# A graph layer's first pass: edge weights applied at the eviction from PSUM instead of in the one-hot blocks

### What does this kernel compute?

```python
xn = _layernorm(x)
# graph layer, src, dst: (50000,), iw = edge_weight, ow = edge_weight_n2
h = (xn - mean(xn, 0)) * rsqrt(var(xn, 0) + EPS) * gamma + beta
feat_in  = h @ W_in + b_in
feat_out = h @ W_out + b_out
a_in  = segment_sum(feat_in[src] * iw[:, None], dst, num_segments=N)
a_out = segment_sum(feat_out[dst] * ow[:, None], src, num_segments=N)
xi = concatenate((a_in, a_out), 1) @ W_x2i + b_x2i
...                       # gates with h @ W_h2h
x = x + gnn + mixer(xn)
x = x + moe(_layernorm(x))
```

### Which lines change?

The broadcast carries the targets alone, VectorE's block is a plain one-hot block of ones, and ScalarE takes each group's rows out of PSUM in four instructions, each with the edges' weights as a scale per partition. In the branch for unsorted edges the copy of the weights is dropped as well.

```diff
-        bc_dram = nc.dram_tensor("edges_by_target", (2, EC * P), f32, kind="Internal").ap()
+        bc_dram = nc.dram_tensor("targets_in_order", (EC * P,), f32, kind="Internal").ap()
...
-        BC = [cut(RING, o, 2, QE) for o in (0, 2 * QE, 4 * QE)]
+        BC = [RING[:, o:o + QE] for o in (0, QE, 2 * QE)]
...
             sp.wait_ge(s_dflt, 1)
-            sp.wait_ge(s_ew, 16 * 6)
-            for a, plane in ((0, 1), (1, 3)):
-                sp.dma_start(bc_dram[a, 0:whole].rearrange("(b q r) -> q b r", b=3, q=P), EF[:, plane, 0:3, :]).then_inc(s_lin, 16)
-                sp.dma_start(bc_dram[a, whole:EC * P].rearrange("(q r) -> q r", r=P),
-                             EF[0:EC - 3 * P, plane, 3, :]).then_inc(s_lin, 16)
+            sp.dma_start(bc_dram[0:whole].rearrange("(b q r) -> q b r", b=3, q=P), EF[:, 1, 0:3, :]).then_inc(s_lin, 16)
+            sp.dma_start(bc_dram[whole:EC * P].rearrange("(q r) -> q r", r=P),
+                         EF[0:EC - 3 * P, 1, 3, :]).then_inc(s_lin, 16)
...
-                sp.dma_start(BC[i % 3], bc_dram[:, ds(g * QE, QE)].partition_broadcast(P)).then_inc(s_bc[i % 3], 16)
+                sp.dma_start(BC[i % 3], bc_dram[ds(g * QE, QE)].partition_broadcast(P)).then_inc(s_bc[i % 3], 16)
...
-                act.activation(rows[:, :, 1:C], ps[:, :, 1:C], ACT.Copy)
                 cols = (g * QC).with_bounds(min_val=0, max_val=EC - QC)
+                for j in range(QC):
+                    act.activation(rows[:, j, 1:C], ps[:, j, 1:C], ACT.Copy,
+                                   scale=R4[:, PL_WOUT, ds((cols + j).with_bounds(min_val=j, max_val=EC - QC + j), 1)])
                 act.activation(rows[:, :, 0:GW:C], R4[:, 0:2, ds(cols, QC)].rearrange("p w j -> p j w"),
                                ACT.Copy).then_inc(s_ev, 1)
...
-                v.scalar_tensor_tensor(OHT[i % 2], BC[i % 3][:, 0, :], target_no[:, i:i + 1], BC[i % 3][:, 1, :],
-                                       ALU.is_equal, ALU.mult).then_inc(s_oht, 1)
+                v.tensor_scalar(OHT[i % 2], BC[i % 3], target_no[:, i:i + 1], None, ALU.is_equal).then_inc(s_oht, 1)
```

More of the change, by code:

```diff
@@ L283, in gps_layer @@
         LINT = cut(F1, 0, EC, 4)
-        LINA = [F1[:, o:o + EC] for o in (1568, 1960)]
+        LINA = F1[:, 1568:1568 + EC]
         SREC = cut(F1, 2400, FS, 4)
@@ L529, in _ @@
             n_parts = [0]
-            sp.wait_ge(s_lin, 16 * 4)
+            sp.wait_ge(s_lin, 16 * 2)
             sp.wait_ge(s_go, 1)
@@ L663, in _ @@
                 gp.wait_ge(s_addr0, 1)
-                gp.wait_ge(s_lin, 16 * 4)
+                gp.wait_ge(s_lin, 16 * 2)
                 def scatter_turn(i):
@@ L684, in _ @@
                 moved.want(gp, 16)
[L685 to L689, removed]
+                st.link(gp, gp.tensor_copy(LINA, LINT[:, :, PL_DST]))
+                gp.dma_start(bc_dram.rearrange("(q r) -> q r", q=P), LINA).then_inc(s_moved, 16)
+                moved.want(gp, 16)
                 with nc.allow_non_contiguous_dma("records of four numbers"):
```

### What did one profiled run look like?

One profiled execution on the slowest core, in us unless ns is written; L12 is line 12 of the kernel. 1 busy time (PEld: TensorE's weight loads), 2 busy tenths in 40 slices (PEclk: granted clock), 3 DMA queues, 4 the chain that ended last, 5 costly groups with the idle time before them and its releaser, 6 DMA issues.

```text
span 1377.4 us, 28010 instructions
## 1 busy us (share of the span) xinstructions
PE 1196.2 (87%) x7147; PEld 987.1 (72%) x7147; DVE 649.6 (47%) x1472; ACT 559.9 (41%) x1467; POOL 856.4 (62%) x870
## 2 busy tenths in 40 slices
PE   2487888779898999978798899999999998999977
PEld 1355566567666676768798899999998776666655
DVE  5984235541343222264454455555544445544522
ACT  6343332332223334344454445465555643224312
POOL 4677777777777777777777777677777741101100
PEclk9999899889999999989999999999999999999989
DMA  5566666788887888577777788878864430100100
GB/s 150 170 210 208 205 209 229 228 286 257 305 308 240 268 280 279 184 253 245 245 240 221 240 256 267 247 254 266 264 206 124 134 93 20 39 20 20 39 20 17
DMA packets 121796, 266.52 MB, mean 193 GB/s; under 512 B 22563, under 2 KB 47017, under 8 KB 121641
## 3 DMA queue, kind: packets, MB, share of 16 engines
q1 hardware_dynamic: 82696, 160.40, 37.1%
q0 software_dynamic: 37632, 103.01, 22.5%
q10 hardware_dynamic: 1312, 1.31, 0.3%
HBM read 199.64 MB, written 65.01 MB: 192 GB/s over the span
## 4 chain that ended last, share of the span: by engine, by line
PE 34%; POOL 24%; issue 19%; DMA 11%; DVE 4%; ACT 3%; POOLq 3%; ACTq 2%; SPq 1%; DVEq 0%
POOL XROW L738 14%; PE low_banks L1264 9%; POOL rows_by_source L726 9%; PE bank L1040 7%; DMA XROW<-xn_rows,source_rows 5%; PE low_banks L1040 4%; DMA rows_by_source<-rings,places_by_source 4%; PE low_banks L1300 3%; PE low_banks L1291 3%; ACT rings L930 2%; POOLq L712 2%; PE bank L1219 1%; ACTq L440 1%; DMA rings<-edges_by_target 1%; DVE AGG_in L1444 1%
## 5 line engine op out<-in xcount | busy, mean ns | idle before, releaser
L738 POOL DMA_INDIRECT XROW<-xn_rows,source_rows x392 | 406.0, 1036 | 132.2 <-issue 103.8
L726 POOL DMA_INDIRECT rows_by_source<-rings,places_by_source x392 | 401.7, 1025 | 131.3 <-issue 112.1
L1264 PE MATMUL low_banks<-XROW,rings 128*128 x984 | 269.2, 421 | 59.8 <-ACT rings L908 31.1
L930 ACT ACTIVATE rings<-XROW,small 128x256 f32 x492 | 209.7, 496 | 243.9 <-POOLq L742 184.1
L1291 PE MATMUL low_banks<-rings 128*128 128x128 f32 x1968 | 245.7, 279 | 42.5 <-ACT rings L930 34.1
L1291 PEld LDWEIGHTS low_banks<-rings 128*128 128x128 f32 x1968 | 234.7, 194 | 53.4 <-issue 39.8
L906 ACT ACTIVATE rings<-low_banks x123 | 125.6, 1021 | 346.0 <-PE low_banks L1264 243.0
L1264 PEld LDWEIGHTS low_banks<-XROW,rings 128*128 128x128 f32 x984 | 192.5, 206 | 90.1 <-issue 64.3
L1300 PE MATMUL low_banks<-rings 128*128 128x128 f32 x1968 | 236.5, 276 | 0.0
L1300 PEld LDWEIGHTS low_banks<-rings 128*128 128x128 f32 x1968 | 229.2, 193 | 0.0
L1542 DVE SCALAR_TENSOR_TENSOR rings<-rings,target_no 128x512 f32<-128x512 f32 x123 | 92.2, 750 | 176.3 <-PE low_banks L1264 167.8
(11 more groups left out here) (329 smaller groups left out, 1331.6 us busy)
## 6 DMA issues: line engine op xcount, KB each, us to landing
rings<-rows_by_source SPq DMA_DIRECT2D x123, 514.0 KB
rings<-edges_by_target SPq DMA_DIRECT2D x123, 512.0 KB, 5.3
rows_by_source<-rings,places_by_source POOLq DMA_INDIRECT x392, 3.9
XROW<-xn_rows,source_rows POOLq DMA_INDIRECT x392
xn_rows<-XROW SPq DMA_DIRECT2D x5, 640.0 KB, 6.7
x_plus_mix_rows<-AGG_in SPq DMA_DIRECT2D x5, 640.0 KB, 8.7
h_parts_of_gates<-x_again SPq DMA_DIRECT2D x5, 640.0 KB, 5.4
x_again<-h_parts_of_gates SPq DMA_DIRECT2D x5, 640.0 KB
```

The costliest lines, as they stand in the source:

```text
L726: gp.indirect_dma_start(row_dram[:, :], On(ap=ADDR[:, k:k + 1], axis=0), GST[q % 4][:, j, :], None).then_inc(s_sc[q % 4], 16)
L738: gp.indirect_dma_start(GATH[q % 4][:, j, :], None, xn_dram[:, :], On(ap=SRCI[:, k:k + 1], axis=0)).then_inc(s_ga[q % 4], 16)
L930: last = act.activation(GW_ROWS[i % 2][:, j, :], GATHF[:, ds(at, C)], ACT.Copy, scale=RELW[:, i % 4, j:j + 1])
L1264: last = mm(low[:, ds((slot + (j * C + 1)).with_bounds(min_val=j * C + 1, max_val=1025 + j * C), C - 1)], OHT[i % 2][:, j * P:(j + 1) * P] ...
```

### What were the times without the change?

| what | value |
|---|---|
| median of 3 runs | 1382.42 us |
| profiled execution | 1379.16 us, span 1377.4 us |
| TensorE busy | 1196.2 us (87%) |
| GpSimd (POOL) busy | 856.4 us (62%) |
| VectorE (DVE) busy | 649.6 us (47%) |
| ScalarE (ACT) busy | 559.9 us (41%) |
| broadcast queue q1 | 160.40 MB, 37.1% of 16 engines |
| 300 to 400 us | POOL busy 76.42 us, TensorE 87.89 us, ACT 29.06 us, DMA share 0.89 |

### Did it help?

New time over old: 1.0056, so slower.

The changed kernel takes 1390.22 us (median of 8 runs, 1388.02 to 1399.22) against 1383.23 us for the kernel before (8 runs, 1379.93 to 1389.67): a ratio of 1.0056, 95% interval 1.0033 to 1.0080. It is slower, by about 7 us. The profiled execution took 1389.28 us, its span 1387.5 us; ScalarE is busy 627.3 us, VectorE 619.2 us, GpSimd 838.4 us.

The account below looks back on a forecast made before the run. The prediction took GpSimd's back-to-back scatters to bound the first pass, with the second pass untouched. From 1382 us it took 3 us for earlier blocks and added 2 us for eviction waits: 1381 us, range 1372 to 1394.

Parts of the forecast that it names:

- GpSimd sets the pace: First pass, about 52 to 580 us: GpSimd's 392 scatters, nearly back to back over 522.7 us, were taken as the limit.
- Most of the 118 us disappears: ScalarE's evictions, 0.96 us longer over 123 entries, add 118 us, mostly absorbed by its existing waits for GpSimd and TensorE.
- the 2 us on the path: Groups taking two entries: TensorE waits for the longer eviction in between, adding 2 us to the kernel's time.
- The eviction's own price: ScalarE's eviction: one copy of 1.022 us becomes four scaled ones, 4 x 0.496 = 1.98 us, 0.96 us more.
- The rival: First pass: ScalarE and TensorE together fall behind GpSimd, about 1397 us; slower by over 0.5% had chance 0.24.
- 103.0 us of waiting for free staging slots: ScalarE's existing wait for GpSimd itself; the added 118 us exceed it by 15 us.
- 3 us, in late blocks: First pass: halved broadcast and shorter VectorE operation feed TensorE earlier, winning a few late blocks, 3 us, at most 17.
- 17 us of the pass: GpSimd's scatter stretch: 522.7 us against 506 us of back-to-back issue leaves at most 17 us for anything else.

### Why was the prediction wrong?

**Main cause.** The forecast was 1381 us, most likely within 0.5% of the time before; measured is 1390.22 us, slower by 0.56%. The change makes the eviction from PSUM longer exactly where TensorE waits for it. Four scaled instructions take 1.57 us where one copy took 1.02 us, and where two entries share a group TensorE cannot go on before the eviction is done: its wait grew from 1.09 to 1.74 us. With the rest of the change kept and the single copy put back (rows left without weights) the kernel took 1377.69 us, a ratio of 0.9934 to the kernel before, where the whole change has 1.0056; with the four-instruction eviction alone put into the kernel before it took 1392.08 us, a ratio of 1.0063. In the traces the eviction costs 14.9 us at the last scatter, and the rest of the change gains 7.2 us.

**"GpSimd sets the pace" failed.** The prediction saw scatters almost back to back from 56.6 to 579.3 us and took GpSimd as the one limit of the pass. Back-to-back issue was true on the whole, but two engines were near the limit. From 100 to 470 us the scatters are the largest part of the chain of waits before, with 26.7%, and TensorE's entry work has 17.3%; from 470 us on TensorE's work is 77%, the scatters 3.3%. A wait added to TensorE there had no slack to go into.

**"Most of the 118 us disappears" was right, and the 2 us on the path were mis-sized.** The prediction named the place, groups with two entries, and priced it at 2 us. The last 26 entries show the price. Start-to-start spacings of their matmuls, read off the timelines of the three kernels and matched entry by entry:

| 25 spacings | before | changed | before, eviction in four |
|---|---|---|---|
| 9 where the next entry waits for the eviction just made | 4.28 to 4.32 us each, 38.6 in all | 4.94 to 5.07 us, 44.9 in all | 4.83 to 4.92 us, 43.7 in all |
| 3 others | 4.20, 3.77, 4.20 us | 5.89, 5.46, 5.88 us | 4.19, 3.77, 4.20 us |
| the other 13 | 2.91 to 4.20 us | the same within 0.01 us | the same within 0.08 us |
| sum | 93.97 us | 105.33 us | 99.14 us |

The nine waits cost 6.3 us in the changed kernel (44.9 - 38.6), and three more spacings, in which the granted clock fell (last section), 5.1 us; together 11.4 us (105.33 - 93.97), which turn a lead of 4.3 us on TensorE at 473 us into a lag of 7.0 us at the last entry. With the single copy and the rest of the change the 25 spacings add up to 93.97 us again, and their first entry starts at 469.91 us against 472.76 us: 2.9 us of the loss lie ahead of them. At the last scatter the eviction costs 14.9 us: 587.0 us against 572.1 us.

**The eviction's own price was set too high.** The prediction took 4 x 0.496 us and so 0.96 us more; measured are 1.57 us for the four and 0.55 us more, because one starts before the one ahead of it has ended (474 ns each, 1.57 us for four). To this come 0.11 us by which the eviction starts later (2.63 against 2.52 us behind the matmuls); with a scale that always lies at the same address it started at 2.53 us. The Trainium skill, "ScalarE: Activation LUTs", section "What ACT_TABLE_LOAD costs", gives 280 ns + 0.833 ns an element for an instruction with one operand read per partition and an overlap of 93 ns between neighbours. By the Trainium skill four of 255 elements are estimated at 4 x 492 - 3 x 93 = 1691 ns; the trace agrees in kind, with neighbours that overlap by 109 ns ((4 x 474 - 1570) / 3), and its 1.57 us is what counts. So the time was missed although the eviction grew less than forecast: the share of it that TensorE waits for was set too low.

**The rival had the direction, by the wrong way.** The prediction's way to a slower kernel, 1397 us, let the 118 us added on ScalarE run over its 103.0 us of waiting for free staging slots. Measured, the change adds 67.5 us of work (193.1 against 125.6 us). A run with the short eviction and 76.2 us of extra copies behind its signal took 1376.93 us, as fast as without them. Up to that much more work on ScalarE is free here; a later signal is not.

**The gain was there, larger than said, and it lies in the scatters.** The prediction put 3 us, in late blocks, down to broadcast and VectorE together, and held that a scatter costs GpSimd the same. With the single copy as eviction the last scatter starts 7.2 us earlier than before (572.1 against 579.3 us). The gain is VectorE's: with targets and weights both broadcast, and only the block made by the shorter operation, 572.0 us and 1378.28 us were measured. That operation took 504 ns instead of 750 ns. The Trainium skill, "VectorE: DVE Perf Modes", section "Mode 2×_2P — use both read ports for one tensor", says that an operation with one tensor source in SBUF can run at twice the rate even in fp32, and one with two cannot. The trace agrees in direction: the median is 486 ns and the fastest took 351 ns, where two sources took 750 ns.

The shorter block does not bring its 7 us by a wait of TensorE: the idle time put down to it is 15.6 us before and 17.0 us in the run with the full broadcast. What fell is the scatters' own time, here before and then with the full broadcast:

```profile
L726 POOL DMA_INDIRECT rows_by_source<-rings,places_by_source x392 | 401.7, 1025 | 131.3 <-issue 112.1
...
L724 POOL DMA_INDIRECT rows_by_source<-rings,places_by_source x392 | 393.7, 1004 | 133.2 <-issue 117.6
```

Their busy time falls by 8.0 us, and the idle time ahead of them does not. The median hides it, because only some scatters are long. On the timelines a scatter beside which VectorE does nothing takes at most 0.97 us in every one of the six kernels (151 such scatters before, 167 with the full broadcast). Those that run beside a block (151 and 129 of them) took together 17.5 us more than 0.96 us each before, and 6.8 us more with the shorter operation. The prediction reckoned with the median, 392 x 0.961 us, and so left 17 us of the pass for anything but back-to-back issue; the scatters' busy time lies 25 us above that product (401.7 - 376.7), so these were long scatters and not waits. Why a scatter is longer beside VectorE, no run here shows.

**The two do not add up.** The eviction in four put into the kernel before moves the last scatter by 9.2 us (588.5 - 579.3), the rest of the change by -7.2 us; together they give 7.7 us, not 2.0 us. Of the 5.7 us between, 5.1 us are in the three long spacings, which the kernel with the eviction in four does not have; one trace of each cannot tell whether every execution has them.

### What carries over to other kernels?

Idle time of an engine is slack only if nobody waits for the instruction that grows; ask of each longer instruction who is released by its signal, and how often that one is the last to come. Work that must be added to such an engine belongs behind the signal, where here 76 us of it cost nothing. Where two engines keep about the same pace, look at the chain of waits by stretches: the one that seems to set the pace of the whole may not set that of the end, where a loss is not made up. And read the mean of a repeated instruction beside its median: the scatters' median stood still here while their sum fell by 8 us.

### What was not expected of the hardware?

In the changed kernel's trace TensorE's granted clock falls three times from 470 us to the end of the pass, where it stays at 1.00 in the same work before. (Up to 470 us it has falls in both: the mean is 0.92 before and 0.93 after.) Stretches of that trace (first the stretch and its length, then busy time and instructions of TensorE, its weight loads, VectorE, ScalarE and GpSimd, the granted clock, the DMA share and GB/s):

```profile
476.00:482.00 6.00, 4.30 (x11) 3.33 (x12) 0.52 (x1) 1.71 (x6) 4.22 (x5) 0.72 0.62 184
488.00:494.00 6.00, 4.25 (x16) 3.05 (x15) 1.93 (x2) 2.21 (x7) 4.78 (x5) 0.82 0.76 232
554.00:560.00 6.00, 4.73 (x13) 3.57 (x14) 0.48 (x1) 2.60 (x10) 2.99 (x4) 0.72 0.54 152
```

The timeline at an earlier wait behind which the clock held, at the first of the falls, and the scatter that starves for it:

```profile
450.92 1.98 PE L1262 MATMUL low_banks<-XROW,rings 128*128 x8 [1.75 <-ACT rings L906]
...
477.70 3.33 PE L1262 MATMUL low_banks<-XROW,rings 128*128 x8 [1.75 <-ACT rings L906]
...
484.17 0.96 POOL L722 DMA_INDIRECT rows_by_source<-rings,places_by_source  x1 [2.73 <-ACT rings L906]
```

Between 2.4 and 1.2 GHz a mean of 0.72 says that about half of the stretch ran at the lower level: the eight matmuls took 3.33 us in place of 1.99 us. Each of the three falls lies right behind a wait of 1.75 to 1.78 us for the eviction, and each costs 1.7 us of spacing (5.89 - 4.20, 5.46 - 3.77, 5.88 - 4.20). The length of the wait alone does not decide it: in the same trace the clock held behind waits of 1.75 us (at 438.65 and 450.92 us), 1.74 us (at 542.98 us) and 1.99 us (at 578.09 us). That the waits bring the falls is read from one trace and was not tested; if they do, a longer wait costs more there than its own length.
